# A graph attention layer on eight cores: the first q chunk projected by halves, six homes for the transposed probabilities, a small transfer on POOL, and another order of work

## The edit

- POOL's first instruction is a transfer of 16 words of Wk into a buffer that nobody reads; SP waits for it at the very end.
- The dummies at the start are 10 instead of 9. q's first chunk goes by halves of the tokens and of the weight's columns (high by high, then high by low), with three dummies between, and then the four matmuls with the low weight. VectorE rounds and splits the first pieces to suit.
- The transposed probabilities have six homes instead of two: the two of before, two in the first group's half of qT and two in that of kT.
- The order of the lists of SP, POOL, ScalarE and VectorE changes; TensorE's does not, apart from the first chunk.

```diff
@@ -32,7 +32,7 @@
     OB = 2
     BANKS = 4
     LAST = PAIRS - 1
-    WARM_UP = 9
+    WARM_UP = 10
     WARM_UP_COLS = 104
     RAMP_COLS = 160
     HALF = D // 2
...
         blocksT = [stage_half(0, k) for k in range(2)]
-        probsT = [stage_half(1, k) for k in range(2)]
+
+
+        def first_group_halves(of):
+            flat = of[:, 0].rearrange("p c n -> p (c n)").rearrange("p (t s j q) -> p t s j q", t=2, s=2, j=HEADS)
+            return [flat[:, k] for k in range(2)]
+
+        probsT = [stage_half(1, k) for k in range(2)] + first_group_halves(qT) + first_group_halves(kT)
 
 
...
+        def x_lo_count(g, c):
+
+            return g * CH + c + HG
...
+        def probsT_of(p):
+            return probsT[p % len(probsT)]
+
+        def probsT_free(engine, p):
+
+            if p >= len(probsT):
+                engine.wait_ge(attended, p - len(probsT) + 1)
+            elif p >= 2:
+                engine.wait_ge(scores_done, GP)
...
@@ -264,11 +286,11 @@
             def transpose_across(p):
 
                 sp.wait_ge(blocksT_ready, p + 1)
-                wait(sp, attended, p - 1)
+                probsT_free(sp, p)
                 for b in range(2):
                     for kh in range(2):
                         qh = 1 - kh
-                        sp.dma_start(probsT[p % 2][quadrant(b, kh), qh], blocksT[p % 2][quadrant(b, qh), kh]
+                        sp.dma_start(probsT_of(p)[quadrant(b, kh), qh], blocksT[p % 2][quadrant(b, qh), kh]
...
             transpose_across(3)
             transpose_across(4)
+            store(0)
             transpose_across(5)
-            store(0)
             transpose_across(6)
...
             store(6)
             store_last_first_half()
+            sp.wait_ge(first_words_in, 16)
             sp.wait_ge(stored, 16 * (PAIRS + 1))
...
 
+            pool.dma_start(first_words[:], Wk[0:1, 0:16]).then_inc(first_words_in, 16)
             nc.gpsimd.memset(minus_half[:], -0.5).then_inc(consts_ready, 1)
             nc.gpsimd.memset(eps_col[:], EPS).then_inc(consts_ready, 1)
...
             add_output_bias(0)
+            shift(3)
             divide(1)
-            shift(3)
             add_output_bias(1)
             divide(2)
             add_output_bias(2)
             add_output_bias(3)
-            add_output_bias(4)
             divide(3)
             shift(4)
+            add_output_bias(4)
+            add_output_bias(5)
             shift(5)
-            add_output_bias(5)
+            divide(4)
             add_output_bias(6)
-            add_output_bias(7)
             negate_mean(0)
+            divide(5)
+            negate_mean(1)
+            shift(6)
             inverse_deviation(0)
-            negate_mean(1)
-            divide(4)
-            divide(5)
-            shift(6)
             inverse_deviation(1)
             shift(7)
-            negate_mean(2)
             divide(6)
             divide(7)
+            negate_mean(2)
             negate_mean(3)
             inverse_deviation(2)
             inverse_deviation(3)
             negate_mean(4)
             inverse_deviation(4)
+            add_output_bias(7)
             negate_mean(5)
             inverse_deviation(5)
...
             weight_hi("k", 2)
-            split_hi(0, 3)
             split_hi(1, 0)
             weight_hi("k", 3)
+            split_hi(1, 1)
+            split_hi(1, 2)
             weight_hi("v", 0)
-            split_hi(1, 1)
+            q_to_sbuf(0)
+            split_hi(1, 3)
             weight_hi("v", 1)
-            split_hi(1, 2)
             weight_hi("v", 2)
-            split_hi(1, 3)
+            q_to_sbuf(1)
             weight_hi("o", 0)
-            weight_hi("v", 3)
-            q_to_sbuf(0)
-            q_to_sbuf(1)
-            weight_hi("o", 1)
             q_to_sbuf(2)
...
             copy_diagonal(4)
+            exponential(6)
             normalise(0)
-            exponential(6)
             normalise(1)
             exponential(7)
-            sum_squares(2)
             copy_diagonal(5)
             copy_diagonal(6)
+            copy_diagonal(7)
             attention_hi(4)
             attention_hi(5)
-            copy_diagonal(7)
+            sum_squares(2)
             sum_squares(3)
             normalise(2)
+            normalise(3)
             attention_hi(6)
+            attention_hi(7)
             sum_squares(4)
-            attention_hi(7)
             sum_squares(5)
-            normalise(3)
             normalise(4)
             bring_in_square_root()
             sum_squares(6)
...
 
+            def first_pieces():
+
+                for i, cols in enumerate(in_parts("q", 0)):
+                    ts = slice(i * HOST_GN, (i + 1) * HOST_GN)
+                    dve.wait_ge(w_part_in("q", 0, i), 16)
+                    nc.vector.tensor_copy(w_hi["q"][:, 0, cols], staged["q"][:, 0, cols]).then_inc(w_hi_ready["q"], 1)
+                    dve.wait_ge(x_hi_ready, i + 1)
+                    nc.vector.tensor_tensor(x_lo[:, 0, 0, ts], x_raw[:, 0, 0, ts], x_hi[:, 0, 0, ts].bitcast(F32),
+                                            ALU.subtract).then_inc(x_lo_ready, 1)
+                weight_lo("q", 0)
+
...
 
-            weight_hi("q", 0)
-            weight_lo("q", 0)
-            split_lo(0, 0)
+            first_pieces()
             weight_lo("k", 0)
+            split_lo(0, 1)
             weight_hi("q", 1)
-            split_lo(0, 1)
+            weight_hi("q", 2)
             weight_lo("q", 1)
-            weight_hi("q", 2)
             weight_lo("k", 1)
-            weight_hi("q", 3)
             split_lo(0, 2)
             weight_lo("q", 2)
+            weight_hi("q", 3)
             weight_lo("k", 2)
+            weight_lo("q", 3)
             split_lo(0, 3)
             split_lo(1, 0)
-            weight_lo("q", 3)
-            weight_lo("k", 3)
-            weight_lo("v", 0)
-            weight_lo("v", 1)
             split_lo(1, 1)
...
 
+            def first_q_chunk():
+
+                for g in range(HG):
+                    ts = slice(g * HOST_GN, (g + 1) * HOST_GN)
+                    for part, cols in enumerate(in_parts("q", 0)):
+                        ms = range(cols.start // P, cols.stop // P)
+                        pe.wait_ge(x_hi_ready, g + 1)
+                        pe.wait_ge(w_hi_ready["q"], part + 1)
+                        for m in ms:
+                            nc.tensor.matmul(ps_r[:, m, ts], w_hi["q"][:, 0, m * P:(m + 1) * P], x_hi[:, 0, 0, ts],
+                                             start=g == 0, stop=False)
+                        pe.wait_ge(x_lo_ready, g + 1)
+                        for m in ms:
+                            nc.tensor.matmul(ps_r[:, m, ts], w_hi["q"][:, 0, m * P:(m + 1) * P], x_lo[:, 0, 0, ts],
+                                             start=False, stop=False)
+                        if g == 0 or part:
+                            nc.tensor.matmul(ps_s[:1, CH - 1, :RAMP_COLS], nc.const_aps.tensor(0.0, [P, 1]),
+                                             nc.const_aps.tensor(0.0, [P, RAMP_COLS]), start=True, stop=True)
+                pe.wait_ge(w_lo_ready["q"], 1)
+                for m in range(CH):
+                    nc.tensor.matmul(ps_r[:, m, :], w_lo["q"][:, 0, m * P:(m + 1) * P], x_hi[:, 0, 0, :],
+                                     start=False, stop=False)
+
...
-            for c in range(CH - 1):
+            first_q_chunk()
+            project_first("k", ps_s, 0)
+            for c in range(1, CH - 1):
                 project_first("q", ps_r, c)
                 project_first("k", ps_s, c)
```

More of the change, by code:

```diff
@@ L85, in graph_attention_layernorm @@
         eps_col = sb("eps_col", [P, 1])
+        first_words = sb("first_words", [1, 16])
         last_std = sb("last_std", [P, 2])
@@ L126, in graph_attention_layernorm @@
         consts_ready = sem("consts_ready")
+        first_words_in = sem("first_words_in")
         w_hi_ready = {n: sem(f"w{n}_hi_ready") for n in "qkvo"}
@@ L302, in _ @@
                 load_weight("v", Wv, c)
-            sp.wait_ge(x_lo_ready, CH)
+            sp.wait_ge(x_lo_ready, x_lo_count(0, CH - 1))
             for c in range(CH):
@@ L460, in copy_diagonal @@
                 act.wait_ge(blocksT_ready, p + 1)
-                wait(act, attended, p - 1)
+                probsT_free(act, p)
                 for b in range(2):
                     for h in range(2):
-                        nc.scalar.copy(probsT[p % 2][quadrant(b, h), h], blocksT[p % 2][quadrant(b, h), h]
+                        nc.scalar.copy(probsT_of(p)[quadrant(b, h), h], blocksT[p % 2][quadrant(b, h), h]
                                        ).then_inc(diag_copied, 1)
@@ L507, in _ @@
             weight_hi("k", 0)
-            weight_hi("k", 1)
             split_hi(0, 1)
             split_hi(0, 2)
+            weight_hi("k", 1)
+            split_hi(0, 3)
             weight_hi("k", 2)
-            split_hi(0, 3)
             split_hi(1, 0)
```

(104 more changed lines are left out.)

## What the kernel has to compute

```python
q, k, v = heads(x @ Wq + bq), heads(x @ Wk + bk), heads(x @ Wv + bv)
scores = einsum('bhqd,bhkd->bhqk', q, k) / sqrt(32)
attn = softmax(where(adj == 0, -inf, scores), axis=-1)
out = einsum('bhqk,bhkd->bhqd', attn, v).transpose(0, 2, 1, 3).reshape(b, 64, 512)
return layernorm(x + out @ Wo + bo)      # no scale or shift, eps 1e-5
```

## The kernel as it stood

| | before |
|---|---|
| median of 3 runs | 118.8 us (118.42 to 119.34) |
| the profiled execution: its time / its span | 118.77 us / 116.9 us |
| span of the eight cores | 114.0 to 116.9 us |
| busy: TensorE, VectorE, ScalarE, POOL | 108.6, 77.1, 64.7, 49.7 us |
| share of the chain that ended last | PE 79%, DMA 5%, ACT 5%, SP's queue 4% |
| granted TensorE clock, 0 to 105 us / 105 to 117 us | 1.00 / 0.96 |
| DMA share in 6 to 20 us | 0.98 to 0.99 |

### Profiler output for the unedited kernel

How to read it: one execution, slowest core, us unless ns; L and a number is a source line. 1 busy time by engine, 2 the same in 40 slices (tenths; PEclk the granted TensorE clock), 3 DMA queues, 4 the chain that set the end, 5 groups by cost and what they waited for, 6 DMA issues and landing times.

```text
span 116.9 us, 3382 instructions; the slowest of 8 cores (114.0 to 116.9 us)
## 1 busy us (share of the span) xinstructions
PE 108.6 (93%) x1444; PEld 86.7 (74%) x1444; DVE 77.1 (66%) x113; ACT 64.7 (55%) x107; POOL 49.7 (42%) x59
## 2 busy tenths in 40 slices
PE   7399999999999999999999999999999999899910
PEld 5155788888878888888888788878888787688900
DVE  0171785690887989994843998879977994406551
ACT  4222613736900059368166069946698669946961
POOL 1000000000000298699997099648993960152330
PEclk9999999999999999999999999999999999999998
DMA  2799999782000047994021023200124113420425
GB/s 73 166 261 276 328 265 352 179 246 104 0 1 6 6 86 107 294 391 116 0 67 28 0 53 77 63 0 6 34 62 117 65 34 86 149 102 2 179 90 179
DMA packets 9183, 13.60 MB, mean 116 GB/s; under 512 B 1360, under 2 KB 3920, under 8 KB 9168
## 3 DMA queue, kind: packets, MB, share of 16 engines
q1 hardware_dynamic: 8736, 12.99, 38.7%
q10 hardware_dynamic: 432, 0.39, 1.0%
HBM read 9.18 MB, written 2.10 MB: 96 GB/s over the span
## 4 chain that ended last, share of the span: by engine, by line
PE 79%; DMA 5%; ACT 5%; SPq 4%; issue 2%; POOL 1%; DVE 1%; POOLq 0%; ACTq 0%
PE ps_r L798 13%; PE ps_r L799 12%; PE ps_r L800 12%; PE ps_s L878 5%; PE ps_r L914 4%; SPq L271 4%; PE ps_r L915 4%; PE ps_r L918 4%; PE ps_r L897 4%; DMA x_raw<-in_xT 4%; PE ps_r L813 3%; PE ps_r L818 3%; PE ps_s L813 3%; PE ps_r L823 3%; PE ps_s L823 2%; PE ps_s L818 2%
## 5 line engine op out<-in xcount | busy, mean ns | idle before, releaser
L342 POOL TENSOR_TENSOR x_raw<-x_raw,row_max 128x1024 f32<-128x1024 f32 x8 | 15.6, 1962 | 43.6 <-DVE row_max L639 43.6
L464 ACT COPY w_stage<-w_stage 32x512 f32<-32x512 f32 x32 | 19.7, 617 | 3.8 <-PE ps_r L897 2.0
L349 POOL TENSOR_TENSOR x_raw<-x_raw,row_inv 128x1024 f32<-128x1024 f32 x8 | 15.2, 1912 | 1.6 <-DVE row_inv L645 1.6
L454 ACT ACTIVATE x_raw<-x_raw 128x1024 f32<-128x1024 f32 x8 | 8.5, 1059 | 10.6 <-POOL x_raw L342 10.5
L914 PE MATMUL ps_r<-wo_hi,oT_hi 128*128 128x512 f32 (+1 forms) x36 | 13.2, 373 | 0.0
L915 PE MATMUL ps_r<-wo_lo,oT_hi 128*128 128x512 f32 (+1 forms) x36 | 12.9, 366 | 0.0
L798 PE MATMUL ps_r<-wv_hi,x_hi 128*128 128x512 f32 x32 | 12.9, 403 | 0.0
L799 PE MATMUL ps_r<-wv_lo,x_hi 128*128 128x512 f32 x32 | 12.5, 390 | 0.0
L800 PE MATMUL ps_r<-wv_hi,x_lo 128*128 128x512 f32 x32 | 12.4, 389 | 0.0
L633 DVE TENSOR_TENSOR x_raw<-ps_s,no_edge 128x1024 f32<-128x1024 f32 x8 | 9.4, 1212 | 2.8 <-PE ps_s L878 2.8
L643 DVE TENSOR_REDUCE row_sum<-x_raw 128x16 f32<-128x1024 f32 x8 | 9.6, 1203 | 1.7 <-ACT x_raw L454 1.7
(11 more groups left out here) (84 smaller groups left out, 222.8 us busy)
## 6 DMA issues: line engine op xcount, KB each, us to landing
resid<-in_x SPq DMA_DIRECT2D x4, 512.0 KB, 8.9
w_stage<-w_stage SPq DMA_DIRECT2D x32, 64.0 KB, 2.1
x_raw<-in_xT SPq DMA_DIRECT2D x7, 256.0 KB, 8.2
out<-resid SPq DMA_DIRECT2D x7, 256.0 KB, 2.2
w_stage<-in_Wk SPq DMA_DIRECT2D x4, 256.0 KB, 8.1
w_stage<-in_Wv SPq DMA_DIRECT2D x4, 256.0 KB, 7.0
x_raw<-in_Wo SPq DMA_DIRECT2D x4, 256.0 KB, 6.3
w_stage<-in_Wq SPq DMA_DIRECT2D x3, 256.0 KB, 8.3
```

Of the source, the lines that this page charges most:

```text
L342: nc.gpsimd.tensor_tensor(scores[p % SB], scores[p % SB], row_max[:, p % SB, :].unsqueeze(2).to_broadcast([P, HEADS, NODES]), ALU.subtract ...
L349: nc.gpsimd.tensor_tensor(scores[p % SB], scores[p % SB], row_inv[:, p % SB, :].unsqueeze(2).to_broadcast([P, HEADS, NODES]), ALU.mult).th ...
L464: nc.scalar.copy(probsT[p % 2][quadrant(b, h), h], blocksT[p % 2][quadrant(b, h), h]).then_inc(diag_copied, 1)
```

## A guess before measuring

TensorE was taken to bound the kernel from first projection to last. Gains of 1.4 + 1.0 - 0.5 + 0.2 = 2.1 us of 118.8 gave 116.7 us, range 115.2 to 118.6.

## On the chip

The edit saved 0.6% of the run time.

| | before | after |
|---|---|---|
| median, in runs that took turns | 119.37 us (118.42 to 120.45, 20 runs) | 118.42 us (118.03 to 120.51, 20 runs) |
| ratio after / before, 95% interval | | 0.994 (0.9913 to 0.9968) |
| the profiled execution: its time / its span | 118.77 / 116.9 us | 118.3 / 116.5 us |
| span of the eight cores | 114.0 to 116.9 us | 115.9 to 116.5 us |

The account below looks back on a forecast made before the run.

Parts of the forecast that it names:

- TensorE bounds the kernel, so a gain at its start is handed on: Whole kernel: TensorE bounds it from first projection to last, holding 79% of the span in the chain of waits.
- The start 1.4 us earlier: Head: working by halves, TensorE begins at about 4.4 instead of 5.85, right behind ten dummies; gain 1.4 us.
- full pace 2 us sooner (1 us): Head: without the gap, TensorE's full pace comes some 2 us earlier, which gives 1 us.
- 0.5 for the halves: Head: sixteen matmuls of 256 columns replace eight of 512, with weight loads of 0.34 us; about 0.5 us lost.
- Closing the gap before the first real matmul brings full pace sooner: Head: full pace came after 4.5 us of unbroken work; without the gap it was expected some 2 us earlier.
- The data of the next chunks lie 3 us ahead of TensorE, so the lead survives: Behind the first chunk: data lie 3 us ahead of TensorE, so a lead of 2 us survives.
- Every later stage starts from the scores and moves with TensorE: After the head: every later stage starts from scores and moves with the lead of 2 us.
- ScalarE's new order in the tail is worth 0 to 0.3 us either way: Tail: ScalarE's reordered steps were to gain or lose 0 to 0.3 us.
- The six homes are worth 0.3 us: Attention: six homes remove a wait, at the end at most 0.4 us for a transposed block, say 0.3.
- the sum took 0.2 for homes and tail together: Last term of the forecast's sum, 0.2 us gained, beside 1.4, 1.0 and minus 0.5.
- 11 us behind the last attention: Tail: one of three places time could come out of, beside the head and a 0.4 us wait.

Follow-up runs that it names:

- the kernel with two homes: Changed kernel with pair 4's sum of squares put back and two homes for the transposed probabilities instead of six; 131.08 us median.

## Review

### Why the prediction was wrong

The main cause: the change makes TensorE end 2.9 us sooner, and its new order of ScalarE's and POOL's last steps gives 2.5 of them back. From TensorE's last matmul to the end of the span it was 5.46 us before (111.48 to 116.94) and 7.94 after (108.57 to 116.51). Two moves do it. ScalarE's sum of squares of pair 4 went behind the attention cast of pair 7, which has to wait for the output projection of pair 5; in the changed kernel the sum's operands were ready at 99.63 us and it began at 103.56. And POOL's addition of the output bias of pair 7 (1.26 us) went behind pair 4's last step and in front of pair 5's mean. The Trainium skill, "PSUM — Partial Sum Buffer", section "Engine vs sequencer instructions", calls the queues of ScalarE, VectorE and GpSimd "strict FIFO"; the trace agrees: the sum stood ready for 3.9 us, and for 2.4 of them ScalarE was idle in front of the waiting cast. With the sum alone put back the changed kernel took 115.64 us, 0.972 of the kernel before; with the addition alone put ahead 117.31 us, 0.983; and the two moves alone, made in the kernel before, cost 2.2% (122.11 us). The three agree with the sizes read from the trace. The two causes are not of one rank: with the sum put back the late addition cost only about 0.2 us, so it is dear only behind the late sum.

The two moves cost 3.1 us; 0.7 of it came back because the new order takes the normalisation of pair 3 (0.8 us of ScalarE) out of the stretch behind pair 5's sum. With pair 4's sum put back, the way from TensorE's last matmul to the end was 4.9 to 5.0 us on the eight cores, where it had been 5.4 to 5.6 before. That the normalisation does this is read from the traces; it was not moved by itself.

Point by point:

- TensorE bounds the kernel, so a gain at its start is handed on: right as far as TensorE goes. The new head alone, in the kernel before, took 117.16 us, 0.983.
- The start 1.4 us earlier, full pace 2 us sooner (1 us), less 0.5 for the halves, 1.9 us in all: a little low. The first k matmul of the slowest core came 2.3 us sooner (12.20 to 9.92). The start gave 1.5 of them (5.85 to 4.33). The pace gave about 0.9: counted from the first real matmul, full pace came after 2.4 us instead of 4.5, as forecast. The mis-sized term is the halves, which cost about 0.1 us and not 0.5: at full pace matmuls of 256 columns started 0.12 us apart against 0.23 for 512, at half pace 0.21 against 0.43, and only the first matmul behind a dummy or a stand took 0.1 us more, at either width; the halves have one such place more.
- Closing the gap before the first real matmul brings full pace sooner: not shown as the reason, and not sure to work. In the profile of the kernel with the new head alone one core of eight began at 4.39 us and stayed at half pace until 10.2. With 14 dummies and a stand of 1.1 us the pace was full at once.
- The data of the next chunks lie 3 us ahead of TensorE, so the lead survives: in the changed kernel, yes. With the new head and the old orders TensorE stood 0.7 and 0.8 us on two cores, because ScalarE waited for Wk's second chunk before it rounded x's. The new order, which rounds x first, is what kept this term at nothing.
- Every later stage starts from the scores and moves with TensorE: true for TensorE's own work to its end, not for ScalarE and POOL in the tail.
- ScalarE's new order in the tail is worth 0 to 0.3 us either way: this is the step that failed. It was worth 2.5 us to the worse, together with POOL's, and I had not sized POOL's at all. The tail of before was in the trace: pair 5's sum of squares (106.93) was in the chain that ended last, and it began only 1.05 us after the projection that feeds it; in the changed kernel that way took 4.17 us. I took the order lists of the diff as noise and didn't ask, for each step moved, what stands in front of it and what that waits for. I also wrote of 11 us behind the last attention: its last matmul ended at 102.93 us, 14 us before the end. What lies 11 us before the end is ScalarE's cast of its output (105.96), which waits for pair 5's projection, the same cast behind which the sum was put.
- The six homes are worth 0.3 us (the sum took 0.2 for homes and tail together): about right for what hangs on the homes, less than the whole. From the first attention matmul to TensorE's end it took 44.4 to 45.3 us on the eight cores before and 44.0 to 44.2 after, 0.6 us less in the middle. In the kernel before, TensorE waited 0 to 0.8 us a core for the last transposed blocks; the queue that sends them had waited 16 us, in three stretches, for the attention that frees a home, and sent the last two pairs' blocks from 94.61 us on. After the change it waited for no attention and sent them from 88.87, and TensorE's wait is gone. The rest of the 0.6 is homes and new orders together: the new orders with two homes had a stall of 2.3 us, so the two can't be priced one by one.
- Against the head alone (117.16 us), the changed kernel with the one sum put back (115.64 us) is better by 1.1 points of the ratio; each interval is up to 1% wide to either side, but no run of the one is as fast as the slowest of the other. About 0.5 us of it is the shorter tail, the rest TensorE's (homes, and the order that rounds x first).

That 118.42 us lies within the forecast's range proves nothing for it: the gain was 0.6% and not 1.8%, for a loss that the sum did not hold.

TensorE's pace was a large part of what the head brings. With 14 dummies instead of 9 in the kernel before, and nothing else, the first real matmul of the slowest core came no sooner (5.94 against 5.85 us), but at 1.19 us for four matmuls of 512 columns instead of 2.08, and the kernel took 0.985 of the time. The granted clock in the profile reads 1.00 for both paces in this stretch, though a later fall does show in it (0.54 from 7.4 to 10.8 us on core 1 of the kernel before); the start-to-start times tell the paces apart: 512 columns in 0.43 us is 1.2 GHz, and 0.23 us is near the other level of 2.4. The Trainium skill, "TensorE: Matmul & The Clock Gate", section "Part 1: The HAM clock gate (the "warmup" mystery)", says that the array starts at the lower level and that activity releases it; the trace agrees: every core began at half pace, and on five of eight the 14 dummies on zeros were enough to reach full pace. The same section of the Trainium skill says that the moment of release varies from run to run; here it varied from core to core of one run. Two cores of the kernel before were at full pace from their first real matmul on (4.85 and 4.95 us) and finished at 114.6 and 114.0 us, the other six at 116.4 to 116.9; one of these had also started at 4.85 us, at half pace, and took 116.5. After the change all eight were close together, 115.9 to 116.5. That spread stood in the line of the cores' spans from the start, and the two cores with one start show that the pace in the head is worth about 1.9 us.

Not tried: POOL's transfer of 16 words alone. It takes POOL 0.73 us at 1.24 us, when POOL has nothing to do, and nothing in the traces waits for it.

### What to carry to other kernels

When a change shortens the engine that bounds the kernel, follow the chain from that engine's last instruction to the end once more in the new order: what was hidden there has to be short now. In a written order, a step that is ready early and is put behind one that waits is held for the whole wait, and so is what follows from it on other engines (here 2.4 us of idle ScalarE, and behind it a 1.26 us addition that otherwise cost about 0.2); a diff that only moves lines is to be sized step by step like any other. And compare the cores' spans before anything else: two cores that are 2 us faster with the same program tell what the others lose.

### What the runs showed of the hardware

- Fourteen dummies with one weight column and one row of output brought full pace by themselves on five of eight cores, at 3.4 to 5.1 us, and a stand of 1.12 us after them did not take it away. With nine dummies and stands of 0.8 to 1.8 us, three cores had it at once and five did not. One of the three (core 1, first real matmuls 0.24 us apart from 6.0 to 6.5 us) lost it again from 7.6 to 11.1 us (0.42 apart, granted clock 0.54 over 7.4 to 10.8): it can be lost inside unbroken work that follows a stand.
- In five of five runs of the kernel with two homes, cores ran in pairs of neighbours (0 and 1, 2 and 3, 6 and 7, not always the same) at a mean granted clock of 0.82 to 0.84; in the profiled run it stood at 0.81 from about 16 us on. The Trainium skill, "TensorE: Matmul & The Clock Gate", section "Seeing it yourself", tells of a peak-current limiter that takes a whole die to 13/16 of the clock (0.81) once three of its cores run dense matmuls. The level agrees. The rest doesn't: in the profiled run it was two cores of each die, while the other two stayed at 0.97 to 0.99, and all four cores of a die were slow in two of the five runs only; and the kernel before, which has all eight cores busy with matmuls, ran at 0.96 to 1.00. What sets it off in that kernel stays open.
